# Chunk 0 of a message-passing kernel: first messages ahead of the next chunk's columns, third raw half projected within the chunk

**Trace summary.** The page is one execution under the profiler, slowest core; times in us unless marked ns, Lnnn a source line. Parts: engine busy times, 40 slices in busy tenths (PEclk is TensorE's granted clock), DMA queues, the critical chain, the costliest instruction groups (busy, mean ns, idle before and its releaser), DMA issues.

```text
span 3887.5 us, 71399 instructions
## 1 busy us (share of the span) xinstructions
PE 3174.8 (82%) x15646; PEld 2155.2 (55%) x15646; DVE 2668.5 (69%) x6635; ACT 1317.0 (34%) x2373; POOL 2900.8 (75%) x3088
## 2 busy tenths in 40 slices
PE   7888888888887878788888887888788888887887
PEld 6555555555555555555555555555555555555554
DVE  5777667666667667667666667667667666667666
ACT  4333333333333333333333333333333333333332
POOL 6777777777777777777777777777777777777775
PEclk9999888898888898888898888898888898888888
DMA  8222222222222222222222222222222222222221
GB/s 245 59 60 61 61 61 64 64 64 66 65 66 65 62 66 65 66 65 65 64 64 66 65 66 65 62 65 65 65 65 65 64 64 65 65 66 65 62 68 53
DMA packets 264842, 265.93 MB, mean 68 GB/s; under 512 B 117907, under 2 KB 215302, under 8 KB 264438
## 3 DMA queue, kind: packets, MB, share of 16 engines
q0 software_dynamic: 98272, 201.46, 20.2%
q1 hardware_dynamic: 151652, 55.20, 5.6%
q10 hardware_dynamic: 14642, 6.85, 0.6%
HBM read 241.41 MB, written 28.21 MB: 69 GB/s over the span
## 4 chain that ended last, share of the span: by engine, by line
POOL 69%; issue 24%; PE 3%; SPq 1%; DMA 1%; DVE 1%; POOLq 0%; ACT 0%; ACTq 0%; DVEq 0%
POOL rows L670 69%; SPq L407 1%; PE win_ps L826 1%; DMA x_ring<-in_x 1%; PE w_ps L717 1%; PE hid_ps L781 0%; PE w_ps L804 0%; PE hid_ps L785 0%; SPq L403 0%; PE hid_ps L708 0%; PE row_ps L741 0%; PE w_ps L800 0%; POOLq L332 0%; POOLq L658 0%; POOLq L660 0%
## 5 line engine op out<-in xcount | busy, mean ns | idle before, releaser
L670 POOL DMA_INDIRECT rows<-projected,idx x2905 | 2741.1, 944 | 891.1 <-issue 885.7
L1029 ACT ACTIVATE h<-hid_ps,bias 128x448 f32<-128x448 f32 x896 | 566.8, 633 | 1338.7 <-PE hid_ps L785 922.3
L804 PE MATMUL w_ps<-w_diag,h 128*128 128x256 f32 x3136 | 936.9, 423 | 0.0
L826 PE MATMUL win_ps<-msg,one_hot 128*64 128x256 f32 x6250 | 800.1, 388 | 0.0
L781 PE MATMUL hid_ps<-emb,w_groups 128*128 128x224 f32 x1792 | 555.1, 483 | 298.4 <-DVE emb L1261 293.9
L1331 DVE TENSOR_TENSOR dot<-rows,own_ps 128x1344 f32<-128x1344 f32 (+1 forms) x227 | 346.3, 1525 | 580.7 <-DMA rows<-projected,idx 580.6
L804 PEld LDWEIGHTS w_ps<-w_diag,h 128*128 128x128 f32 x3136 | 656.1, 216 | 146.5 <-issue 34.3
L781 PEld LDWEIGHTS hid_ps<-emb,w_groups 128*128 128x128 f32 x1792 | 468.1, 270 | 396.6 <-issue 313.9
L800 PE MATMUL w_ps<-b_rows,ones_bf 128*128 128x512 bf16 (+1 forms) x896 | 352.8, 394 | 379.6 <-DVE msg L1352 369.5
L826 PEld LDWEIGHTS win_ps<-msg,one_hot 128*64 128x64 f32 x6250 | 400.5, 136 | 472.6 <-issue 326.3
L1343 DVE TENSOR_TENSOR msg<-w_ps,rows 128x256 f32<-128x256 f32 (+1 forms) x896 | 343.6, 383 | 201.2 <-PE w_ps L804 200.8
(11 more groups left out here) (151 smaller groups left out, 2380.0 us busy)
## 6 DMA issues: line engine op xcount, KB each, us to landing
stage<-projected SPq DMA_DIRECT2D x6048, 0.5 KB
rows<-projected,idx POOLq DMA_INDIRECT x2905, 2.5
stage<-projected ACTq DMA_DIRECT2D x864, 0.5 KB
old_sum<-node_sum SPq DMA_DIRECT2D x112, 64.0 KB
node_sum<-new_sum SPq DMA_DIRECT2D x112, 64.0 KB
node_sum<-in_x SPq DMA_DIRECT2D x1, 6250.0 KB, 24.0
x_ring<-in_x ACTq DMA_DIRECT2D x24, 256.0 KB, 4.8
projected<-proj SPq DMA_DIRECT2D x24, 256.0 KB, 4.8
```

Of the source, the lines that this page charges most:

```text
L670: pool.indirect_dma_start(rows[b][h][:, v - h * HALF_V, :], None, rows_of[:, :], bass.IndirectOffsetOnAxis(ap=column[:, v:v + 1], axis=0))\
L804: last = nc.tensor.matmul(bank[:, 2 * P * j:2 * P * (j + 1)], h2[b][:, t * P:(t + 1) * P], w2_diag[:, :], start=False, stop=j == len(pairs ...
L826: last = nc.tensor.matmul(win_ps[s * WINDOW:(s + 1) * WINDOW, 0:MSG], one_hot[b][:, v, :], msg[h][:, v - h * HALF_V, 0:MSG], start=v < 2, ...
L1029: nc.scalar.activation(to[:, i * HCOL:(i + 1) * HCOL], hid_ps[n % 2][:, 0:HCOL], ACT.Silu, bias=bias01[:, layer:layer + 1]).then_inc(hid_c ...
```

**Old kernel.**

- time, median of 3 (lowest to highest): 3891.0 us (3890.03 to 3894.1)
- profiled execution, its own time: 3889.39 us
- span of the profile: 3887.5 us
- GpSimd busy: 2900.8 us (75%)
- TensorE matmuls busy: 3174.8 us (82%)
- VectorE busy: 2668.5 us (69%)
- ScalarE busy: 1317.0 us (34%)
- the chain that ended last: 69% GpSimd gathers, 24% issue, 3% TensorE, 1% each of SyncE's queue, DMA and VectorE

**Reference program.**

```python
rhat = edge_vec / (norm(edge_vec) + 1e-12);  Y1 = SQ3 * rhat
emb  = radial_embedding(edge_length)                    # 8 Gaussians
h = silu(emb @ mlp_w0 + mlp_b0); h = silu(h @ mlp_w1 + mlp_b1)
w = (h @ mlp_w2 + mlp_b2).reshape(-1, 4, MUL)           # MUL = 32
xs = s @ W_up0 / MUL ** 0.5;  xv = einsum('nmc,mk->nkc', v, W_up1) / MUL ** 0.5
ss = xs[senders]; vv = xv[senders]                      # the gathers
m0 = w[:, 0] * ss;                 m1 = w[:, 1] * ss * Y1
m2 = w[:, 2] * vv;                 m3 = w[:, 3] * einsum('emc,ec->em', vv, Y1) / SQ3
msg_s = segment_sum(concat([m0, m3]), receivers)
msg_v = segment_sum(concat([m1, m2]), receivers)
out = concat([msg_s @ W_out0, einsum(msg_v, W_out1)]) / (2 * MUL) ** 0.5 / 16
x = layernorm(x + out)
```

**Patch.** In chunk 0 VectorE makes the messages of the first half before the columns of chunk 1. The third raw half (chunk 1's first) is transposed, copied, projected and copied back within chunk 0 instead of at the start of chunk 1. Its banks are `win_ps` for the transposes and `upd_ps` for the projections; both copies are ScalarE's, where before VectorE copied the transposes. TensorE and ScalarE have a chunk 0 of their own in which these steps stand between the others.

```diff
@@ tensor
-            def project_nodes(g, half, tiles, first=False):
+            def project_nodes(g, half, tiles, first=False, to=None):
                 pe.wait_ge(xT_copied, g + 1)
                 if not first:
-                    pe.wait_ge(proj_copied, g - 1)
+                    pe.wait_ge(proj_copied, g - 1 if to is None else g)
...
             def place_windows(k, b, at):
                 c = 2 * k + b
+                if at == 0:
+                    pe.wait_ge(proj_copied, raw_done(*RAW[2]))
...
-            def transpose_edges(g, c, h, v0, v1):
+            def transpose_edges(g, c, h, v0, v1, to=None):
                 if v0 == 0:
                     pe.wait_ge(gathered[c][h], 16 * HALF_V)
-                if (c, h) == RAW[2] and v0 == 0:
-                    pe.wait_ge(hid_copied, 16)
-                    pe.wait_ge(w_used, 8)
-                pe.wait_ge(xT_copied, g - 1)
+                pe.wait_ge(xT_copied, g - 1 if to is None else g)
...
+            def first_chunk(k, b):
+                third = list(raw_groups(2, 3))
+
+                def turned(i):
+                    transpose_edges(*third[i], to=win_ps)
+
+                def projected(i):
+                    g, _, _, v0, v1 = third[i]
+                    project_nodes(g, g % 2, [P] * (v1 - v0), to=upd_ps)
+
+                edge_weights(k, b, 0, 0, (0, 1))
+                turned(0)
+                edge_weights(k, b, 0, 0, (2, 3))
+                projected(0)
+                turned(1)
+                transpose_rows(0, 1, 1)
+                projected(1)
+                turned(2)
+                edge_weights(k, b, 0, 1, (0, 1))
+                projected(2)
+                turned(3)
+                hidden(0, 1, 1, 0)
+                projected(3)
+                for i in range(4):
+                    hidden(0, 1, 1, 1, (i,))
+                    if i == 0:
+                        pe.wait_ge(xT_copied, third[3][0] + 1)
+                    sum_messages(k, b, 0, 0, 4 * i, min(4 * i + 4, HALF_V))
+                edge_weights(k, b, 0, 1, (2, 3))
...
-                if at == 1:
-                    project_edges(raw_groups(2, 3))
+                if at == 0:
+                    first_chunk(k, b)
+                    return
@@ scalar
-            def copy_edges(g, c, h, v0, v1):
+            def copy_edges(g, c, h, v0, v1, of=None):
...
+            def turn_edges(g, c, h, v0, v1):
+                act.wait_ge(xT_ready, g + 1)
+                act.wait_ge(proj_ready, g - 1)
+                nc.scalar.activation(xT[:, g % 2, 0:(v1 - v0) * P], win_ps[:, 0:(v1 - v0) * P], ACT.Copy)\
+                  .then_inc(xT_copied, 1)
+
+            def first_chunk():
+                third = list(raw_groups(2, 3))
+                turn_edges(*third[0])
+                copy_edges(*third[0], of=upd_ps)
+                turn_edges(*third[1])
+                edge_norms(1)
+                copy_edges(*third[1], of=upd_ps)
+                turn_edges(*third[2])
+                gaussians(1)
+                copy_edges(*third[2], of=upd_ps)
+                turn_edges(*third[3])
+                silus(1, 1, 0)
+                copy_edges(*third[3], of=upd_ps)
+                cast_rows(1, 0, 2)
+                silus(1, 1, 1)
...
-                if at == 1:
-                    for group in raw_groups(2, 3):
-                        copy_edges(*group)
-                if norms and from_chunk(at, LAG + 1):
...
+                if at == 0:
+                    first_chunk()
+                else:
+                    if norms and from_chunk(at, LAG + 1):
...
@@ vector
-                if at == 1:
-                    for g, _, _, v0, v1 in raw_groups(2, 3):
-                        copy_xT(g, g % 2, n=(v1 - v0) * P)
+                if at == 0:
+                    messages(k, b, at, 0)
                 if has_next(at):
                     edge_columns(*nxt, at_next)
                 window_place(k, b, at)
-                messages(k, b, at, 0)
+                if at != 0:
+                    messages(k, b, at, 0)
```

More of the change, by code:

```diff
@@ L710, in transpose_nodes @@
                 last.then_inc(xT_ready, 1)
-            def project_nodes(g, half, tiles, first=False):
+            def project_nodes(g, half, tiles, first=False, to=None):
                 pe.wait_ge(xT_copied, g + 1)
                 if not first:
-                    pe.wait_ge(proj_copied, g - 1)
+                    pe.wait_ge(proj_copied, g - 1 if to is None else g)
                 for i, n in enumerate(tiles):
-                    last = nc.tensor.matmul(w_ps[half][0:n, i * P:(i + 1) * P], xT[:, half, i * P:i * P + n],
+                    last = nc.tensor.matmul((to or w_ps[half])[0:n, i * P:(i + 1) * P], xT[:, half, i * P:i * P + n],
                                             wup[:, :], start=True, stop=True)
@@ L849, in project_out @@
                 last.then_inc(upd_ready, 1)
-            def transpose_edges(g, c, h, v0, v1):
+            def transpose_edges(g, c, h, v0, v1, to=None):
                 if v0 == 0:
                     pe.wait_ge(gathered[c][h], 16 * HALF_V)
-                if (c, h) == RAW[2] and v0 == 0:
-                    pe.wait_ge(hid_copied, 16)
-                    pe.wait_ge(w_used, 8)
-                pe.wait_ge(xT_copied, g - 1)
+                pe.wait_ge(xT_copied, g - 1 if to is None else g)
                 for i, v in enumerate(range(v0, v1)):
-                    last = nc.tensor.transpose(hid_ps[g % 2][:, i * P:(i + 1) * P], rows[c][h][:, v, :], ident[:, :])
+                    last = nc.tensor.transpose((to or hid_ps[g % 2])[:, i * P:(i + 1) * P], rows[c][h][:, v, :],
+                                               ident[:, :])
                 last.then_inc(xT_ready, 1)
@@ L1030, in silus @@
                                          bias=bias01[:, layer:layer + 1]).then_inc(hid_copied, 1)
-            def copy_edges(g, c, h, v0, v1):
+            def copy_edges(g, c, h, v0, v1, of=None):
                 act.wait_ge(proj_ready, g + 1)
                 nc.scalar.activation(rows[c][h][:, v0:v1, :].rearrange("p v f -> p (v f)"),
-                                     w_ps[g % 2][:, 0:(v1 - v0) * P], ACT.Copy).then_inc(proj_copied, 1)
+                                     (of or w_ps[g % 2])[:, 0:(v1 - v0) * P], ACT.Copy).then_inc(proj_copied, 1)
+            def turn_edges(g, c, h, v0, v1):
[18 more added lines that the diff above has]
+                silus(1, 1, 1)
             def copy_placed(c):
@@ L1044, in chunk @@
                 at_next = None if at is None else at + 1
-                if at == 1:
-                    for group in raw_groups(2, 3):
-                        copy_edges(*group)
-                if norms and from_chunk(at, LAG + 1):
[L1049 to L1062, removed]
+                if at == 0:
+                    first_chunk()
+                else:
+                    if norms and from_chunk(at, LAG + 1):
+                        deviation(turn_ln, c - LAG - 1)
+                    if has_next(at):
+                        edge_norms(c + 1)
+                        gaussians(c + 1)
+                    if from_chunk(at, 1):
+                        copy_windows(c - 1)
+                    if has_next(at):
+                        silus(c + 1, nxt[1], 0)
+                    if from_chunk(at, 1):
+                        copy_placed(c - 1)
+                    if has_next(at, 2):
+                        cast_rows(*after(k, b, 2), None if at is None else at + 2)
+                    if has_next(at):
+                        silus(c + 1, nxt[1], 1)
                 if b == 0 and in_stage(at):
```

**Estimate beforehand.** GpSimd's gathers were taken to set the end, with chunk 6's start released by VectorE's idx. 7.5 us saved, over 5 given back as longer waits, left about 2 us net: 3888.5 us, range 3884 to 3893.

**After the run.** The kernel needs nearly the same time, 0.16% less.

The changed kernel took 3885.47 us (median; 3883.04 to 3890.11), the kernel before, in the same comparison, 3891.29 us. The ratio is 0.9984 with a 95% interval of 0.9977 to 0.9991: faster by 6 us, with 3.5 to 9 us inside the interval. The profiled execution took 3883.99 us.

What follows compares the result with a forecast made beforehand.

Steps and rivals of the forecast that it cites:

- GpSimd's gathers set the end, and only the start of chunk 6 counts, which idx releases: GpSimd never waits visibly after chunk 6's first gather at 236.49 us; VectorE's idx released it, after 5.42 us idle.
- The first release of rows comes near 83 us, the first gather of chunk 2 moves 7.5 us forward, and over 5 us of that is given back: Rows release from 90.46 to near 83 us; gather at 91.25 moves 7.5 us forward, over 5 lost to longer waits.
- The third half's projection, 105.8 to 112 us, leaves chunk 1: Start of chunk 1: this projection goes, helping the message sum at 116.81 us start about 2 us earlier.
- Chunk 0's hidden layers end some 6 us later, offset_list near 109 us: Chunk 0: columns after messages and ScalarE's interleaved copies put the hidden layers' end 6 us later; offset_list from 102.65 us.
- SyncE's late plain gathers delay chunk 4's index rows and may eat some of the gain: SyncE's queue: chunk 4's index rows land about 6 us later, near 163, eating some of the 2 us.
- the forecast's way to a slower kernel: Plain gathers start 10 us late or more, chunk 2's activations held 5 us beyond slack: about 3896 us; slower 0.04.

**Why the prediction was right about the outcome and short on the size.**

The main cause of the gain: the change takes the projection of the third raw half out of the start of chunk 1, where TensorE, VectorE and ScalarE did it one after the other while the next chunk's index rows waited. From the end of ScalarE's chunk 0 to the row transposes it was 9.97 us before and 1.58 us after, 8.39 us less. Chunk 0 takes 2.85 us more, and the difference travels through chunks 1 to 5 to the idx column that lets GpSimd begin chunk 6: 236.49 us before, 231.07 us after. With the third half moved alone, and the messages in their old order, the kernel ran at 0.9986 of the time before (0.9977 to 0.9995); the full change ran at 0.9984 (0.9977 to 0.9991); with the messages moved alone it ran at 1.0005 (0.9996 to 1.0014). The time forecast, 3888.5 us with a range of 3884 to 3893, holds the measured 3885.47 us, but the range was wide against the effect: the gain was forecast at 2 us and measured at 6.

- *GpSimd's gathers set the end, and only the start of chunk 6 counts, which idx releases.* Right. The first gather of chunk 6 moved by 5.42 us and the span by 5.3 us; GpSimd still waited 5.62 us there.
- *The first release of rows comes near 83 us, the first gather of chunk 2 moves 7.5 us forward, and over 5 us of that is given back.* Right on the move: the release ended at 82.90 us and the gather went from 91.25 to 83.69 us. It gave back 2.1 us of 7.56, not over 5, but only because the chain behind it had gained more. The early release itself is worth nothing: with that gather held at about its old time, in the otherwise changed kernel, the ratio was 0.9981 (0.9972 to 0.9990).
- *The third half's projection, 105.8 to 112 us, leaves chunk 1.* Right, and the term that matters; 8.39 us by the rows, with the wait ahead of it and the restart behind it. The 6.2 us of the forecast's rows are the work alone, but its sum, 6 us more in chunk 0 and 2 us less in all, takes the term at some 8 us.
- *Chunk 0's hidden layers end some 6 us later, offset_list near 109 us.* This is the step that failed. It was 2.85 us, at 105.50 us. Because of it the message sum of chunk 1 was forecast 2 us earlier and came 5.61 us earlier (116.81 to 111.20), and the net was put at 2 us where the ratio says 6: the 3.5 us too much here are nearly all of the 3.6 us missed at the message sum. The prediction gives the 6 us as one term, and the rows split it. Chunk 1's columns started 8.07 us later, behind the messages (79.99 to 88.06 us), and two of ScalarE's copies of the third half made the way from there to the end of the exponential 0.89 us longer. But 6.1 us came back, for which the prediction names no term: the second hidden layer followed the start of the first after 4.34 us (93.79 to 98.13), where before it took 10.44 us (84.83 to 95.27). Of this 5.2 us are the edge weights that stood between the two layers, where they waited for VectorE's messages; now they run ahead of the first layer. The other 0.9 us is the first layer itself, 4.98 us before at a mean clock of 0.66 and 4.06 us now at the full clock.
- *SyncE's late plain gathers delay chunk 4's index rows and may eat some of the gain.* Right in mechanism, small: the rows were issued 4.08 us later, ScalarE waited for them, and the chain lost 0.34 us (5.61 us ahead at the end of chunk 1's turn, 5.27 us at chunk 2's). The rows had been expected near 163 us, and ScalarE cast them at 160.64; the gathers themselves began 2.85 us later (104.36 to 107.21), as offset_list did, and not the 10 us or more of the forecast's way to a slower kernel.

On the clock, the Trainium skill, "TensorE: Matmul & The Clock Gate", "Part 1: The HAM clock gate", says that the array is granted half its rate when it has been idle. The rows agree: the layer ran at a mean of 0.66 behind 2.8 idle microseconds, began at 0.50 behind 4.3, and ran at 1.00 where transposes and projections stood in the wait. How much of the 5.4 us the clock alone gave was not isolated by a run: with the third half moved alone the layer also ran at full clock. An estimate comes from the run with the messages moved alone, whose first layer ran at a mean of 0.54: there the second layer followed the start of the first after 5.81 us (92.98 to 98.79), against 4.34 us in the full change. By these rows the full clock is worth some 1.5 us within the changed order, though other work stands in that stretch too. In the kernel before, the low clock cost less than it seems: the edge weights behind the first layer started at 90.61 us, right behind VectorE's release of their buffer at 90.46 us, and so a faster layer alone would not have let them start sooner.

On the cost of ScalarE's interleaved copies: they took 0.58 to 0.60 us for four tiles and 0.38 us for two, where about 0.6 us had been put. The chain from r_clip to the end of the exponential took 4.36 us before (79.99 to 84.35) and 5.25 us after (88.06 to 93.31), with two of the copies between its two table loads. The Trainium skill, "ScalarE: Activation LUTs", "What ACT_TABLE_LOAD costs", states about 1283 ns for a table load; the trace agrees, 1.28 us each.

**What to carry to other kernels.**

When an engine's long wait is closed by an earlier release, follow it to the next thing the engine waits for: if a later wait ends on another chain, only what that chain gains arrives; here 7 us off a 12.8 us gap were worth nothing. One-time work between two turns of a pipelined loop can cost its whole latency across the engines there, as the 8.4 us did here, and not its busy time on one of them, so it is best moved into a stretch in which each engine waits anyway. When an order is changed, add up what it takes out of a stretch as well as what it puts in, and price each step by its dependencies and at the clock it will then have.

**What had not been expected of the hardware.**

TensorE's lower clock in a stretch of only 5 us: the same 16 matmuls took 5.0 us at a mean of 0.66 in the kernel before, 6.0 us at a mean of 0.54 with the messages moved alone, and 1.78 us for each 8 in the changed one. A few transposes put into the wait ahead of them went with the full clock, even where 2.3 us of idleness was left (the third half moved alone). These are readings of one profiled execution each; the one with the gather held, which has the same work in the wait as the full change, had the full clock as well. And the profiled executions differ by up to 1.5 us in when chunk 0 begins, with the same code ahead of it, which is a quarter of the effect that was studied.
